# Embedding tower with pairwise interactions: chunks turned on VectorE, look-ups of later tiles beside the first tile

## What was changed

A chunk is now gathered with the samples of each field on 32 partitions (one table of all cold tables, row numbers made on VectorE), so that one VectorE instruction turns it in 32x32 blocks straight to its place; the TensorE transposes, the identity and the ScalarE copies of turned chunks are gone. The plan looks up only the first tile ahead. The look-ups of tiles 2 to 4 stand between the groups of the first tile, and the hot groups of those tiles among its cold ones. Of the 104 one-hot matrices 40 are made by ScalarE in two passes (the distance to the row number, then relu of one minus it) and 64 by VectorE; they have six slots in place of four, and the ids of the hot fields stand in four slots of one chunk. The places of the MLP's steps between the groups are spread anew.

```diff
@@ -88,8 +90,10 @@
 SCRATCH = 4096
 PROD_SLOTS = 4
 T_SLOTS = 3
-ONEHOT_SLOTS = 4
+ONEHOT_SLOTS = 6
+IDS_SLOTS = 4
 ROW_SLOTS = 6
+ROW_NUMBERS = 32
 
...
@@ -106,19 +110,12 @@
         if len(groups) > 1:
             plan.append(("z", len(groups) - 2, 0, 0))
 
-    open_groups = []
-    for n in range(TILES):
-        for c in range(HOT):
-            plan.extend(("hot", n, c, k) for k in range(ROW_BLOCKS[c]))
-            if open_groups:
-                group(*open_groups.pop(0))
-            open_groups += [(n, of) for of in HOT_GROUPS if of[0] == c]
-    for x, of in enumerate(open_groups):
-        if x == 1:
-            plan.append(("turn", 0, HOT, 0))
-        group(*of)
-
-    for n in range(TILES):
+    plan.extend(("hot", 0, c, k) for c in range(HOT) for k in range(ROW_BLOCKS[c]))
+    steps = beside_first_tile()
+    for k, (n, of) in enumerate(first_tile()):
+        group(n, of)
+        plan.extend(steps[k])
+    for n in range(1, TILES):
         steps = steps_of(n)
         for k, of in enumerate(COLD_GROUPS):
             group(n, of)
@@ -127,20 +124,56 @@
     return plan, groups
 
 
-TURN_AT = {0: 4, 8: 5, 13: 6, 20: 7, 28: 8, 37: 9}
-HID1_FROM = ((1, 2, 3, 4, 5, 6, 7), (9, 9, 10, 10, 11, 11, 12), (14, 14, 15, 16, 17, 18, 19),
-             (21, 22, 23, 24, 25, 26, 27))
-HID2_FROM = ((29, 30, 31, 32), (33, 34, 35, 36))
-OUT_FROM = (38, 39)
+def first_tile():
+
+
+    hot = [[(n, of) for of in HOT_GROUPS] for n in range(TILES)]
+    blocks = [[(0, of) for of in COLD_GROUPS if of[2][0] == b] for b in range(1, Z_BLOCKS)]
+    return hot[0] + blocks[0] + hot[1] + blocks[1] + blocks[2] + blocks[3] + hot[2] + blocks[4] + blocks[5] + hot[3]
+
+
+
+LOOK_UPS = {(1, 0): (0, (2, 2, 2, 2)), (1, 1): (4, (2, 2, 2, 2)), (1, 2): (8, (3, 3, 2, 2)),
+            (2, 0): (12, (2, 1, 1, 1, 1, 2)), (2, 1): (18, (1, 1, 1, 1, 2, 2)), (2, 2): (24, (2, 1, 1, 1, 1, 1, 1, 2)),
+            (3, 0): (32, (1, 1, 1, 1, 1, 1, 2)), (3, 1): (39, (1, 1, 1, 1, 1, 1, 2)),
+            (3, 2): (46, (1, 1, 1, 1, 1, 1, 1, 1, 2))}
+
+
+def beside_first_tile():
+    order = first_tile()
+    steps = [[] for _ in order]
+    for c in range(HOT, CHUNKS):
+        first = min(k for k, (n, of) in enumerate(order) if n == 0 and of[0] == c)
+        steps[first - 2].append(("turn", 0, c, 0))
+    for (n, c), (first, counts) in LOOK_UPS.items():
+        done = 0
+        for k, many in enumerate(counts):
+            steps[first + k] += [("hot", n, c, done + x) for x in range(many)]
+            done += many
+    steps[-4].append(("turn", 1, HOT, 0))
+    return steps
+
+
+def on_act(n, c, k):
+
+    return k < 8 and (k % 2 == 1 if n > 0 else c > 0 and k % 4 == 3)
+
+
+TURN_AT = {0: 4, 8: 5, 14: 6, 20: 7, 29: 8, 37: 9, 46: CHUNKS}
+HID1_FROM = ((1, 2, 3, 4, 5, 6, 7), (9, 10, 11, 12, 14, 15, 16), (17, 18, 19, 21, 22, 23, 24),
+             (26, 27, 28, 29, 30, 31, 33))
+HID2_FROM = ((34, 35, 36, 37), (39, 40, 41, 42))
+OUT_FROM = (44, 45)
 
 
 def steps_of(n):
 
     steps = [[] for _ in range(NC)]
     for k, c in TURN_AT.items():
-        steps[k].append(("turn", n, c, 0))
-    if n + 1 < TILES:
-        steps[45].append(("turn", n + 1, HOT, 0))
+        if c < CHUNKS:
+            steps[k].append(("turn", n, c, 0))
+        elif n + 1 < TILES:
+            steps[k].append(("turn", n + 1, HOT, 0))
     if n > 0:
         for m, at in enumerate(HID1_FROM):
             for t, k in enumerate(at):
@@ -159,7 +192,7 @@
 
 def ends_job(kind, n, c, k):
 
-    return (kind == "turn" or (kind == "hot" and k == ROW_BLOCKS[c] - 1)
+    return ((kind == "hot" and k == ROW_BLOCKS[c] - 1)
             or (kind == "hid1" and k == Z_BLOCKS - 1)
             or (kind == "hid2" and k == HID1 // P - 1) or (kind == "out" and k == HID2 // P - 1))
 
...
@@ -169,6 +202,14 @@
 FILLS = {job: x + 1 for x, job in enumerate(j for j in JOBS if j[0] != "hot")}
 HOT_STEPS = [(n, c, k) for kind, n, c, k in PLAN if kind == "hot"]
 HOT_STEP = {x: j for j, x in enumerate(HOT_STEPS)}
+ON_ACT = [on_act(*x) for x in HOT_STEPS]
+
+
+def made_to(j):
+
+    return (j + 1 - sum(ON_ACT[:j + 1]), sum(ON_ACT[:j + 1]))
+
+
 
 Z_OF = [(n, of[2][0]) for n, of in GROUPS]
 Z_ENDS = sorted((max(g for g in range(NG) if Z_OF[g] == x), x) for x in set(Z_OF))
...
@@ -389,29 +456,24 @@
         @block.gpsimd
         def _(pool):
             for n in range(TILES):
-                pool.dma_start(ids_all[:, n * BT:(n + 1) * BT, :], ids_v[:, n * BT:(n + 1) * BT, :],
-                               ).then_inc(ids_loaded[n], 16)
-            for n in range(TILES):
-                pool.wait_ge(ids_loaded[n], 16)
                 for c in range(HOT, CHUNKS):
+                    if n == 0:
+                        pool.wait_ge(rows_known, c - HOT + 1)
                     q = turns_to(n, c) - 1
                     if q >= ROW_SLOTS:
-                        before = q - ROW_SLOTS
-                        pool.wait_ge(aux_filled, FILLS["turn", before // COLD, HOT + before % COLD])
-                    for s in range(PER):
-                        field = FIELD[PER * c + s]
-                        for b in range(BT):
-                            nc.gpsimd.indirect_dma_start(
-                                rows[:, q % ROW_SLOTS, b, s * DIM:(s + 1) * DIM], None, x[f"tbl_{field}"],
-                                bass.IndirectOffsetOnAxis(ap=ids_all[:, n * BT + b, field:field + 1], axis=0),
-                            ).then_inc(gathered[q % ROW_SLOTS], 16)
+                        pool.wait_ge(turned, q - ROW_SLOTS + 1)
+                    for j in range(GATHERS):
+                        at = n * GATHERS + j
+                        nc.gpsimd.indirect_dma_start(
+                            rows[:, q % ROW_SLOTS, j, :], None, x["tables"],
+                            bass.IndirectOffsetOnAxis(ap=row_of[:, c - HOT, at:at + 1], axis=0),
+                        ).then_inc(gathered[q % ROW_SLOTS], 16)
 
         @block.scalar
         def _(act):
-            for half in range(2):
-                act.dma_start(raw[:, FIRST[half]].rearrange("p k s d -> p (k s d)"),
-                              x["hot"][:, FIRST[half].start * P:FIRST[half].stop * P]).then_inc(first_loaded[half], 16)
-            act.dma_start(row_number[:, :], x["rows"]).then_inc(numbers_loaded, 16)
+            act.dma_start(ids[:, :, :], x["cold_ids"]).then_inc(ids_loaded, 16)
+            act.dma_start(base[:, :], x["base"]).then_inc(ids_loaded, 16)
+            load_hot_ids(act, 0, 0)
...
@@ -432,11 +494,27 @@
                 act.wait_ge(prod_used, g + 1)
                 nc.scalar.activation(z_place(n, b), z_ps[:, :], ACT.Copy).then_inc(z_taken, 1)
 
+            def compare(j):
+                n, c, k = HOT_STEPS[j]
+                u = n * HOT + c
+                act.wait_ge(ids16_loaded[u % IDS_SLOTS], 16 * (u // IDS_SLOTS + 1))
+                act.wait_ge(onehot_used, j - ONEHOT_SLOTS + 1)
+                to = onehot[:, j % ONEHOT_SLOTS, :, :]
+                nc.scalar.activation(to, ids16[:, u % IDS_SLOTS, :, :], ACT.Abs,
+                                     bias=minus_row_number[:, k:k + 1]).then_inc(distance_made, 1)
+                act.wait_ge(distance_made, made_to(j)[1])
+                nc.scalar.activation(to, to, ACT.Relu, bias=1.0, scale=-1.0).then_inc(onehot_made_act, 1)
+
+            ahead = ONEHOT_SLOTS - 1
             for kind, n, c, k in PLAN:
+                if kind == "hot":
+                    j = HOT_STEP[n, c, k] + ahead
+                    if j < len(HOT_STEPS) and ON_ACT[j]:
+                        compare(j)
                 if kind == "z":
                     if n in Z_LAST:
                         take_z(*Z_LAST[n], n)
-                elif kind == "t" or not ends_job(kind, n, c, k):
+                elif kind in ("t", "turn") or not ends_job(kind, n, c, k):
...
-                    act.wait_ge(aux_filled, FILLS[kind, n, c])
-                    if n >= 2:
-
-                        act.wait_ge(prod_made, PAIRS_BEFORE[groups_before(n - 1)])
-                    nc.scalar.activation(et(n, c), aux_ps[:, :], ACT.Copy).then_inc(aux_taken, 1)
                 elif kind == "hid1":
                     if n == 0 and c == 0:
...
                                         row_number[:, k:k + 1], None, ALU.is_equal).then_inc(onehot_made, 1)
 
             def products(g):
                 n, (c, units, _) = GROUPS[g]
-                dve.wait_ge(aux_taken, made_by(n, c))
+                wait_made(dve, n, c)
                 if g >= PROD_SLOTS:
...
 
-            dve.wait_ge(numbers_loaded, 16)
+            def turn(n, c):
+                q = turns_to(n, c) - 1
+                if (n, c) == (1, HOT):
+
+                    dve.wait_ge(onehot_used, len(HOT_STEPS))
+                dve.wait_ge(gathered[q % ROW_SLOTS], 16 * GATHERS * (q // ROW_SLOTS + 1))
+                nc.vector.transpose(et(n, c), rows[:, q % ROW_SLOTS].rearrange("p j d -> p (j d)")).then_inc(turned, 1)
+
```

(104 more changed lines are left out.)

36 lines of the change are left out of this document (20 added, 16 removed).

## The computation

```python
# batch 2048, 40 fields; tables of 1000, 1250, 12500 or 125000 rows of 32 float32
e = jnp.stack([tbl_f[ids[:, f]] for f in range(40)], axis=1)        # (2048, 40, 32)
I, J = np.triu_indices(40, k=1)                                     # 780 pairs
z = jnp.einsum('bke,kef,bkf->bk', e[:, I, :], W, e[:, J, :])        # (2048, 780)
h = jnp.concatenate([z, dense_ctx], axis=1)                         # (2048, 796)
h = jnp.maximum(h @ W_top1 + b_top1, 0.0)                           # 512
h = jnp.maximum(h @ W_top2 + b_top2, 0.0)                           # 256
y = h @ W_top3                                                      # (2048, 1)
```

## Baseline

| what | before |
|---|---|
| median of 3 runs | 716.49 us (715.85 to 717.07) |
| the profiled execution's own time | 715.75 us |
| its span | 714.0 us |
| TensorE (PE) busy | 684.6 us, 96% |
| VectorE (DVE) busy | 567.1 us, 79% |
| ScalarE (ACT) busy | 67.3 us, 9% |
| GpSimd (POOL) busy | 433.9 us, 61% |
| chain that ended last | PE 90%, DVE 7%, DMA 1%, ACT 1%, issue 1% |

### Its profile

How to read it: one execution, slowest core, us unless ns; L and a number is a source line. 1 busy time by engine, 2 the same in 40 slices (tenths; PEclk the granted TensorE clock), 3 DMA queues, 4 the chain that set the end, 5 groups by cost and what they waited for, 6 DMA issues and landing times.

```text
span 714.0 us, 12793 instructions
## 1 busy us (share of the span) xinstructions
PE 684.6 (96%) x5632; PEld 200.6 (28%) x5632; DVE 567.1 (79%) x552; ACT 67.3 (9%) x105; POOL 433.9 (61%) x456
## 2 busy tenths in 40 slices
PE   2699999999999999999999999999999999999998
PEld 0233333322232222222222222222222222222243
DVE  3889997999999886778888877788898777888900
ACT  2201011010000001101010011010100101101011
POOL 5777777777777777777777777777777720000000
PEclk9999999999999999999999999999999999999999
DMA  8953004110000000000001100010000000000000
GB/s 236 307 125 74 14 14 145 16 15 14 14 14 14 14 15 15 14 14 14 15 14 14 15 15 14 14 14 14 14 15 14 14 6 1 2 1 1 1 0 0
DMA packets 24047, 22.96 MB, mean 32 GB/s; under 512 B 8308, under 2 KB 22228, under 8 KB 23832
## 3 DMA queue, kind: packets, MB, share of 16 engines
q0 software_dynamic: 14528, 7.70, 7.2%
q1 hardware_dynamic: 9032, 13.92, 6.7%
q10 hardware_dynamic: 432, 0.53, 0.3%
HBM read 22.11 MB, written 0.01 MB: 31 GB/s over the span
## 4 chain that ended last, share of the span: by engine, by line
PE 90%; DVE 7%; DMA 1%; ACT 1%; issue 1%; DVEq 0%; ACTq 0%
PE t_ps L575 33%; PE z_ps L597 28%; PE aux_ps L618 10%; PE aux_ps L555 8%; PE t_ps L630 3%; DVE prod L515 3%; PE aux_ps L625 3%; PE aux_ps L610 2%; DVE onehot L500 2%; DMA row_number<-const_rows 1%; PE t_ps L634 1%; PE aux_ps L638 1%; DVE prod L518 1%; DVE prod L519 1%; PE z_ps L592 1%
## 5 line engine op out<-in xcount | busy, mean ns | idle before, releaser
L404 POOL DMA_INDIRECT rows<-in_tbl,ids_all x448 | 430.4, 961 | 142.0 <-issue 135.9
L515 DVE TENSOR_TENSOR prod<-t_ps,et_odd 128x1024 f32<-128x1024 f32 x182 | 213.8, 1219 | 50.2 <-PE t_ps L575 49.8
L515 DVE TENSOR_TENSOR prod<-t_ps,et_even 128x1024 f32<-128x1024 f32 x182 | 212.4, 1218 | 30.3 <-PE t_ps L575 29.1
L597 PE MATMUL z_ps<-prod,pick_sb 128*32 128x512 f32 x1680 | 225.9, 605 | 1.8 <-DVE prod L519 1.4
L575 PE MATMUL t_ps<-et_hot,w 32*128 32x512 f32 x840 | 130.7, 640 | 2.7 <-ACT et_even L452 1.4
L555 PE MATMUL aux_ps<-onehot,piece 128*32 128x512 bf16 x1176 | 75.3, 398 | 22.6 <-DVE piece L490 13.8
L597 PEld LDWEIGHTS z_ps<-prod,pick_sb 128*32 128x32 f32 x1680 | 33.4, 108 | 167.8 <-DVE prod L515 133.6
L500 DVE TENSOR_SCALAR onehot<-ids,row_number 128x2048 bf16<-128x2048 int16 (+1 forms) x104 | 68.1, 719 | 12.5 <-DMA row_number<-const_rows 10.9
L618 PE MATMUL aux_ps<-z,w 128*32 128x512 f32 x576 | 73.9, 592 | 0.0
L575 PE MATMUL t_ps<-et_even,w 32*128 32x512 f32 x420 | 69.7, 640 | 0.0
L575 PE MATMUL t_ps<-et_odd,w 32*128 32x512 f32 x420 | 66.9, 640 | 0.0
(11 more groups left out here) (38 smaller groups left out, 156.8 us busy)
## 6 DMA issues: line engine op xcount, KB each, us to landing
rows<-in_tbl,ids_all POOLq DMA_INDIRECT x448, 2.4
ids<-in_hot_ids SPq DMA_DIRECT2D x12, 512.0 KB, 11.2
w<-in_w SPq DMA_DIRECT2D x1, 1792.0 KB, 7.7
raw<-in_hot SPq DMA_DIRECT2D x1, 640.0 KB, 12.7
w<-in_pairs SPq DMA_DIRECT2D x1, 640.0 KB
w<-in_pairs SPq DMA_DIRECT2D x1, 576.0 KB, 11.2
raw<-in_hot ACTq DMA_DIRECT2D x2, 256.0 KB, 5.2
raw<-in_hot SPq DMA_DIRECT2D x1, 512.0 KB, 8.4
```

Of the source, the lines that this page charges most:

```text
L404: nc.gpsimd.indirect_dma_start(rows[:, q % ROW_SLOTS, b, s * DIM:(s + 1) * DIM], None, x[f"tbl_{field}"], bass.IndirectOffsetOnAxis(ap=ids ...
L515: last = nc.vector.tensor_tensor(to, ps[:, :, :], et(n, two[0]).unsqueeze(1).to_broadcast([P, 2, TB]), ALU.mult)
L597: last = nc.tensor.matmul(z_ps[col * DIM:(col + 1) * DIM, :], pick[:, slot, :], prod[:, g % PROD_SLOTS, u, :], start=(block_ > 0 and g == ...
```

## Expected

TensorE and VectorE together bound the first tile, full TensorE the later ones. Gains of 15 us in the first part and 11 us in tiles 2 to 4 gave 716.5 - 26 = 690.5; predicted 690 us, between 676 and 705.

## On the chip

The kernel now needs 1.4% more time.

The kernel became slower: 727.16 us (724.12 to 728.12, median of four) against 716.31 us for four runs of the kernel before, ratio 1.0143 with a 95% interval of 1.0111 to 1.0175. The profiled execution took 728.12 us, its span is 726.3 us, and the granted clock fell from 0.998 to 0.979 of full speed.

A forecast was written before the change was run, and what follows sets the result against it.

The forecast's parts named there:

- VectorE has 27 us free per tile, so the turns fit: Tiles 2 to 4: moved turns cost VectorE an estimated 4 us per tile, within its 27 us free.
- 21 turns of 0.66 us leave a full engine, I count 11: Tiles 2 to 4: 21 chunk turns leave full TensorE, 13.8 us in all, of which 11 us were counted as gain.
- I count 15 for the first part: Up to the first tile's end: VectorE's demand falls by 25 us, ScalarE is near full, so 15 us gain.
- VectorE's relief: Up to the first tile's end: VectorE loses 29 us of one-hot matrices, gains 4 us of turns, so 25 us less.
- The way to the other side: ScalarE falls behind, accumulations and z drains wait: 48 us lost against 36 gained, about 729 us; 5% for slower.

## Afterwards

### Why the prediction was wrong

The prediction was 690 us, by a gain of 15 us up to the end of the first tile and of 11 us in tiles 2 to 4. The kernel took 727.16 us: the first part lost 5.0 us and tiles 2 to 4 lost 7.4 us. The cause is that moved work came too late in two queues. In the later tiles two turns per tile (the transposes of gathered chunks that VectorE took over) stood behind the last group's products in VectorE's queue while TensorE waited for them; in the first tile ScalarE's long one-hot passes stood ahead of the copies and drains, by which ScalarE empties the PSUM buffers and which TensorE waited for. Taking out either alone makes the kernel faster than the one before: with two turns per tile one group earlier it took 714.1 us, and with all one-hot matrices on VectorE 711.7 us. With the early turns, no ScalarE matrix in the first tile and the copies ahead of the passes it took 705.6 us.

- **"VectorE has 27 us free per tile, so the turns fit": the step that failed in the later tiles.** The sum of free time was right, the moment was not. Two of a tile's turns stood directly ahead of the first group of their chunk. VectorE reaches such a turn only behind the products of the last group, and TensorE's transforms waited for it: 2.17 us of idle time at one turn in the second tile, and after it a stretch at 1.2 GHz in which the next group took 4.56 us in place of 2.92. This cost 13.0 us in three tiles. The wait was not even needed: with TensorE waiting only for the chunks that a transform reads, and the turns left late, the kernel took 714.2 us.
- **"21 turns of 0.66 us leave a full engine, I count 11": mis-sized.** They were worth 3.5 us (plan of before, turns on VectorE, MLP steps at their old places: later tiles 426.0 us against 429.5 us). TensorE's busy share of 99% is an average. The turns stood in groups without an MLP step, where TensorE had slack: one such group took 2.65 us with a turn and another 2.62 us without.
- **"I count 15 for the first part": the sign was wrong.** It ended 5.0 us later. The lengths were right (a ScalarE pass 1.99 and 1.91 us, estimated at 2.0 us). The prediction did name the queue behind the passes, but priced it, without a sum, at the 10 us between VectorE's relief of 25 and the 15 that it counted. ScalarE works its queue in order, and the copy of a looked-up chunk and the z drains stood behind passes made for later. The first three look-ups lost 11.45 us that way (with no ScalarE matrix their last copy came at 42.43 us in place of 53.33 us), and only 6.5 us came back afterwards. With no ScalarE matrix anywhere the first tile ended 13.2 us earlier.
- **The way to the other side** that the prediction named, ScalarE falling behind, at 729 us, is half of what happened. It put the whole loss on ScalarE and none on the turns, so that its time lies 2 us from the measured one by luck.
- **What was right.** VectorE's relief is worth something once ScalarE keeps up: with the look-ups spread evenly, the copies ahead of the passes and the turns early, 0, 36 and 18 matrices on ScalarE gave 701.2, 697.6 and 695.7 us. With the 18 the first tile ended at 234.7 us, 14.7 us earlier than in the kernel before: the 15 us could be had, but with another order of the work.

The Trainium skill, "TensorE: Matmul & The Clock Gate", in the table at its head, calls ScalarE's queue a strict FIFO. The traces agree: a copy of 0.58 us whose input was ready at 47.9 us began at 53.33 us, as the pass ahead of it ended. The Trainium skill's "ScalarE: Activation LUTs", section "What ACT_TABLE_LOAD costs", gives about 1,990 ns for 2,048 columns with a bias from a pointer; the trace has 1,993 ns for the first of the two passes, which takes its bias so.

What stays open: the plan of before with turns on VectorE ends its first tile 6.0 us earlier than the kernel before, and most of that, 5.0 us, lies ahead of the last look-ups' z drain (122.94 us against 127.91 us). Six one-hot slots in place of four and the new order of the first loads are both in that run; they were not tried apart. Nor was the new layout of the gathered rows tried without the turns on VectorE.

### What to carry to other kernels

A share of free time says that an operation fits, not that it comes in time: for each moved operation look up what stands ahead of it in its new queue, and who waits for it. A helper engine that also drains the PSUM banks is better kept below full, since each of its long passes can stand before a drain: with 36 matrices on ScalarE it was busy 48 us of 60 and the kernel took 697.6 us, with 18 it was busy 27 us of 60 and the kernel took 695.7 us. And a wait should name what the operation reads; one that asks for more is free only until the order changes.

### What the runs showed of the hardware

An idle stretch of TensorE of 2.17 us (312.5 to 314.7 us in the changed kernel) was followed by a granted clock of 0.50, 1.2 GHz, until between 318 and 319 us, while 0.95 us of idle time at the turn before it had left the clock at full speed. The one of 2.44 us behind a late drain was followed by some 6 us at that clock. The length of the stop alone does not decide it: the traces of the changed kernel and of three others with the late turns (no ScalarE matrix in the first tile, the copy ahead of the pass, all matrices on VectorE) hold twelve stops of 2.16 or 2.17 us at the second late turn of a tile, and the low clock followed eight of them, while four went on at full clock. What set them apart stays open. The low clock cost about as much again as the stop: from one z drain to the next it was 23.09 us without the stop, 24.77 us with the stop at full clock, and 26.42 us with the stop and the low clock.
